# The edge stage's 512-wide one-hot: one comparison of a tensor with a scalar, or one of two tensors

## The diff under test

The code of a column is kept as two equal bf16 numbers side by side instead of one 32-bit float. `prepare` writes it first into a new small tile `ecode` (16 words a partition) and then, doubled and cast, into `ehigh`, which keeps its size. The one-hot of 512 comes from a comparison of two tensors, `iota512` and the doubled code, which is repeated 256 times by a stride of zero over pairs. The result is the same bf16 one-hot. No instruction is added, taken out or moved on any engine; the tiles behind `ecode` in the arena lie 16 words further on.

```diff
-                   ("iota_low", LOWS // 2), ("ekey", 3 * CHUNK), ("ehigh", AHEAD * CHUNK), ("elow", CHUNK // 2),
+                   ("iota_low", LOWS // 2), ("ekey", 3 * CHUNK), ("ehigh", AHEAD * CHUNK), ("elow", CHUNK // 2), ("ecode", CHUNK),
...
-        ehigh = G["ehigh"].rearrange("p (s t) -> p s t", s=AHEAD)
+        ehigh = G["ehigh"].bitcast(BF16).rearrange("p (s t u) -> p s t u", s=AHEAD, u=2)
         elow = G["elow"].bitcast(BF16)
+        ecode = G["ecode"]
...
-                go(dve.scalar_tensor_tensor(ehigh[:, s], ekey[:, 2], float(P), ekey[:, 1], ALU.mult, ALU.add))
-                go(dve.tensor_scalar(ehigh[:, s], ehigh[:, s], HIGHS / 2.0, None, ALU.subtract))
+                go(dve.scalar_tensor_tensor(ecode, ekey[:, 2], float(P), ekey[:, 1], ALU.mult, ALU.add))
+                go(dve.tensor_scalar(ehigh[:, s], ecode.unsqueeze(2).broadcast_to([P, CHUNK, 2]), HIGHS / 2.0, None, ALU.subtract))
...
-                    dve.tensor_scalar(hot[:, t % HOT_RING, :], iota512, ehigh[:, s, t:t + 1], None, ALU.is_equal)
+                    dve.tensor_tensor(hot[:, t % HOT_RING, :].rearrange("p (n u) -> p n u", u=2), iota512.rearrange("p (n u) -> p n u", u=2),
+                                      ehigh[:, s, t:t + 1, :].broadcast_to([P, HIGHS // 2, 2]), ALU.is_equal)
```

## The computation

```python
h = (x_flat @ W_gat).reshape(M, HEADS, NUM_EXPERTS)
src = jnp.concatenate([edge_index[0], loops])
dst = jnp.concatenate([edge_index[1], loops])
a_src = (h * att_src).sum(-1)
a_dst = (h * att_dst).sum(-1)
e = jax.nn.leaky_relu(a_src[src] + a_dst[dst], negative_slope=0.2)
e_max = jax.ops.segment_max(e, dst, num_segments=M)
ee = jnp.exp(e - e_max[dst])
denom = jax.ops.segment_sum(ee, dst, num_segments=M)
alpha = ee / (denom[dst] + 1e-16)
msg = h[src] * alpha[:, :, None]
agg = jax.ops.segment_sum(msg, dst, num_segments=M).reshape(M, HEADS * NUM_EXPERTS) + b_gat
```

## Where the time went without the edit

| | |
|---|---|
| median of 3 runs | 3769.55 us |
| lowest and highest run | 3767.25 and 3776.1 us |
| the profiled execution, its own time | 3775.7 us |
| its span, from the first to the last instruction | 3773.8 us |
| mean granted TensorE clock over the span | 0.861 |
| busy: PE, DVE, ACT, POOL | 2954.0, 2536.7, 1744.0, 1606.6 us |
| the edge stage in the span | about 2683 us (first gather) to 3598 us (last matmul) |

### Its profile

How to read it: one execution, slowest core, us unless ns; L and a number is a source line. 1 busy time by engine, 2 the same in 40 slices (tenths; PEclk the granted TensorE clock), 3 DMA queues, 4 the chain that set the end, 5 groups by cost and what they waited for, 6 DMA issues and landing times. The chain is left out here.

```text
span 3773.8 us, 52148 instructions
## 1 busy us (share of the span) xinstructions
PE 2954.0 (78%) x14491; PEld 1342.0 (36%) x14491; DVE 2536.7 (67%) x4309; ACT 1744.0 (46%) x3385; POOL 1606.6 (43%) x1296
## 2 busy tenths in 40 slices
PE   5999999999994675477635778888799999876638
PEld 1222222222221233366523566666344443322212
DVE  4887887887882776999968766666244445544467
ACT  2887788788883554255423444445422222100000
POOL 1121121121100155699975222320477777777700
PEclk9999999999996666699966776777899999988858
DMA  8345235335311122476630010100211111001115
GB/s 262 81 136 154 58 130 162 66 118 164 83 66 63 54 80 79 140 230 208 213 97 21 29 32 30 39 21 24 69 39 41 35 35 30 19 5 5 4 56 211
DMA packets 236637, 319.91 MB, mean 85 GB/s; under 512 B 51788, under 2 KB 172684, under 8 KB 235928
## 3 DMA queue, kind: packets, MB, share of 16 engines
q1 hardware_dynamic: 206744, 296.77, 25.6%
q0 software_dynamic: 29696, 20.97, 3.1%
HBM read 170.95 MB, written 146.67 MB: 84 GB/s over the span
## 5 line engine op out<-in xcount | busy, mean ns | idle before, releaser
L1498 PE MATMUL banks<-arena 128*128 128x512 bf16 x2240 | 526.0, 388 | 105.5 <-DVE arena L2631 105.4
L959 POOL DMA_INDIRECT arena<-dst_dram,edges_now x336 | 345.9, 1029 | 102.4 <-issue 100.6
L959 POOL DMA_INDIRECT arena<-src_dram,edges_now x336 | 345.8, 1029 | 99.5 <-issue 97.4
L2148 DVE TENSOR_TENSOR arena<-banks,arena 128x512 f32<-128x512 f32 x512 | 317.5, 682 | 96.2 <-PE banks L1005 73.9
L1498 PEld LDWEIGHTS banks<-arena 128*128 128x128 bf16 x2240 | 217.6, 100 | 414.9 <-DVE arena L2631 115.9
L2148 DVE TENSOR_TENSOR keys<-banks,arena 128x512 f32<-128x512 f32 x512 | 317.5, 682 | 60.9 <-PE banks L1005 37.8
L913 POOL TENSOR_TENSOR arena<-arena 128x256 f32<-128x256 f32 x144 | 342.9, 2416 | 16.7 <-ACT arena L1808 16.5
L1686 ACT ACTIVATE arena<-arena 128x512 f32<-128x512 f32 x512 | 287.7, 619 | 130.6 <-DVE arena L2148 88.5
L2386 DVE TENSOR_TENSOR keys<-keys 128x2048 f32<-128x2048 f32 x132 | 343.6, 2642 | 1.9
L1005 PE MATMUL banks<-arena 96*128 96x512 bf16 x1024 | 282.8, 390 | 34.0 <-DVE arena L2148 31.6
L1686 ACT ACTIVATE keys<-keys 128x512 f32<-128x512 f32 x512 | 280.9, 616 | 53.5 <-PE banks L1028 46.7
(11 more groups left out here) (412 smaller groups left out, 5983.7 us busy)
## 6 DMA issues: line engine op xcount, KB each, us to landing
sorted_dram<-zeros SPq DMA_DIRECT2D x8, 8192.0 KB, 29.2
arena<-in_w SPq DMA_DIRECT2D x150, 384.0 KB, 4.0
arena<-parts_dram SPq DMA_DIRECT2D x192, 128.0 KB, 4.8
experts_dram<-keys SPq DMA_DIRECT2D x64, 256.0 KB, 2.1
keys<-experts_dram SPq DMA_DIRECT2D x8, 2048.0 KB, 8.5
parts_dram<-nodes SPq DMA_DIRECT2D x16, 768.0 KB, 3.3
slot_out_dram<-zeros SPq DMA_DIRECT2D x8, 1280.0 KB, 32.0
arena<-sorted_dram SPq DMA_DIRECT2D x150, 64.0 KB, 3.2
```

The lines of the kernel that those rows point to most:

```text
L959: pool.indirect_dma_start(to[:, s, t, :], None, table[:, :], bass.IndirectOffsetOnAxis(edges_now[:, s, n, t:t + 1].bitcast(U32), 0)).then_ ...
L1498: pe.matmul(banks[:, bank, :], still[:, at + u, first * LOWS:(first + 8) * LOWS], hot[:, at + u, :], start=False, stop=False, skip_group_c ...
L2148: dve.tensor_tensor(p_slots[r % 2][:, j, :], banks[:, j, :], table[:, PER_GROUP * g + j, at:at + HALF], ALU.mult).then_inc(masked, 1)
```

## Measured

Run time went down by 0.56%.

The changed kernel takes **3747.54 us** (median of 5 runs, 3741.16 to 3754.22) against 3769.55 us before; the ratio is 0.9944 with a 95% interval of 0.9926 to 0.9963, so 14 to 28 us less. Forecast were 3755 us and a gain of 14.5 us: the right way, inside the range, and somewhat too small.

A forecast was written before the change was run, and what follows sets the result against it. POOL's chain of gathers was taken to bound the edge stage. Terms (a) to (d) gave about 2.0 us a batch against 2.70, over 21 batches -14.7 us; +0.15 at the end made -14.5, so 3755 us, range 3738 to 3780.

The forecast's parts named there:

- (a): Columns 12 to 15, after a batch's last gather lands: gathers lose 0.24 us a batch instead of 0.90, gain 0.66.
- (b): Burst of 8 columns: two gathers in three columns lose 0.24 us together; 0.80 us a batch instead of 1.3.
- (c): Column pairs that wait for PE, 2 or 3 a batch, at loose phase: 0.6 to 0.9 us a batch after.
- (d): Instructions of weigh and prepare hold gathers too; with the phase shifted they may cost about 0.3 us a batch.
- missed gap: Rival: gathers miss the 0.05 us between comparison and next multiplication, waiting for every second one; +17 us, 3786 us, chance 0.13.
- No change: Rival: phases don't lock and every hold counts by its width; 2.63 us a batch, 3768 us, chance 0.25.
- All waits go: Rival: the old tensor-scalar comparison is the whole trouble, so all 57 us of gather waits vanish; 3713 us, chance 0.06.

The follow-up runs named there:

- the pair above: Changed kernel with the code as a 32-bit float, compared as two tensors: code in PSUM 3743.96 us, the same with the code in SBUF 3827.36 us.
- the f32 tensor-scalar comparison: Kernel before with iota512 kept in 32 bits, so that its tensor-scalar comparison is longer: 3778.54 us, ratio 1.0031 to the kernel before.
- the paced kernel: Changed kernel with a memset of 320 words ahead of each column's comparison: 3744.62 us, ratio 0.9952 to the kernel before.

## Afterwards

### Why the prediction was right, point by point

- **What bounds the stage**: POOL's chain of gathers. Shown: in every kernel the medians follow the stretch, from 849.7 us (-1.07%) to 954.1 us (+1.58%). DVE's time doesn't set it: of the kernels that compute everything the one with the most of it (2795.1 us busy) is the fastest, and the one that leaves out the comparison, 102 us less of it than the changed kernel, is slower than that.
- **The comparison's cost**: 0.42 us forecast, 418 ns measured. From last gather to first matmul 5.22 us before, 5.37 after (3544.31 to 3549.68): the +0.15 us, exactly.
- **What holds a gather**: an instruction with two inputs in SBUF, to its end. Shown by the pair above. It is not the only kind: 99 gathers ended 0.82 us after the f32 tensor-scalar comparison, with 11.0 us lost, the gather at 3344.37 waited for a cast with one input, and the paced kernel's waits involve a memset. These holds weren't taken apart by runs of their own.

The terms (a) to (d) can be measured over the whole stage: each gather's time above 0.945 us is given to the DVE instruction whose end lies 0.82 us before the gather's (0.12 us for a cast). In us a batch, all 21 batches (the timeline's rounded durations add up to 1.71 for the changed kernel, where the page's busy time gives 1.69):

| term | forecast | changed | before |
|---|---|---|---|
| (a) columns 12 to 15 | 0.24 | 0.28 | 0.72 |
| (b) columns 0 to 7 | 0.80 | 0.61 | 1.30 |
| (c) columns 8 to 11 | 0.75 | 0.41 | 0.43 |
| (d) `weigh`, `prepare`, `attend` | 0.3 | 0.34 | 0.19 |
| excess under 0.03 us a gather | | 0.07 | 0.06 |

- **(a) After a landing**: right, 0.29 in the batch shown. The gain is less than the 0.66 forecast, because the earlier trace rows have a costly batch: 0.90 lost there, 0.72 on average.
- **(b) Burst**: the step that carried the forecast, and two thirds of the gain. Gathers of 0.95 and 1.16 us in turn, two in three columns, to 0.02 us. What was added for the burst's start wasn't needed.
- **(c) Pairs that wait for PE**: the term that was mis-sized most, 0.75 forecast and 0.41 measured. It was priced as if the phase were loose, at an average. From the fifth to the thirteenth batch it is either 0.08 to 0.11 or 0.73 to 0.75, so here too the phases take few values. The term was 0.43 before, so the change gained nothing in it.
- **(d) weigh**: right on average, but not even: about 0.6 in the last batches, where PE has the pairs alone, and 0.05 to 0.17 in most of the batches before.
- **Sum**: the forecast's terms add up to 2.09 us a batch, which the prediction rounded to 2.0; unrounded its sum gives -12.7 us and 3757 us. Measured are 1.69. The error is in (b) and (c), both too high, and 21 batches make 21 instead of 13 to 15 us.
- **The rivals**: *missed gap* fell; at 3338.95 the gather got in between comparison and multiplication. *No change* by loose phases fell: 1.69 against its 2.63, and the kernel without the comparison waits more, not less. *All waits go* fell: the waits remain, and they end where two-input instructions end. There the Trainium skill (SBUF — State Buffer, Who interferes with whom) is right in saying that a DVE instruction with two SBUF inputs contends with a GpSimd instruction that reads SBUF, and the pair of runs shows that this includes POOL's indirect DMAs. The same section infers that a tensor_tensor leaves descriptor generation alone; the indirect DMAs here are not left alone, as 0.53 us were lost at 3410.03. Whether the making of descriptors waits or the reading of the row numbers in SBUF, no run tells.

### What to carry to other kernels

When a chain of short, regular instructions on POOL sets the time, look not at how long DVE's instructions are but at which of them runs at the instant when POOL asks, and whether that one has two inputs in SBUF; a longer instruction that changes the beat can be worth more than a shorter one, as here, or less, as with the f32 comparison. The safe way is to take the hold away rather than to tune the beat: an operand moved to PSUM made the instructions slower (0.42 to 0.68 us, 0.65 to 1.15 us) and the kernel faster, as long as DVE has the time. Change both instructions of a pair or work out the new beat: the comparison's operand alone took 10.6 us off the stretch, the multiplication's alone added 8.6, since each gather then lost 0.15 us to the comparison. And sum a trace over all batches before calling a term small or large: one batch can differ from the average by a factor of two.

### What the runs showed of the hardware that was not expected

- The hold works both ways. A multiplication that started 0.02 us before a gather took 0.71 instead of 0.65 us (paced kernel), and the f32 tensor-scalar comparison took 0.58 instead of 0.48 us when it met a gather's end, as the bf16 one took 0.45 instead of 0.34; the two-tensor comparison had no such wait at a gather's end.
- Two free-running engines fall into step by themselves: 1.66 us a gather before, 1.36 on average after, 1.25 paced, 1.40 with the low one-hot in PSUM, the same in the bursts of many batches.
- What lies ahead of the stage wanders by 17 us from run to run in kernels that are alike there (first gather at 2668.7 to 2685.9 us). Its cause wasn't looked for.
